# Key sums of an attention kernel: ones loaded in four 32-column groups with the squares moving, then two transposes, in place of 1-column matmuls

## The chip, the cores and the metric

The kernel runs on one core of one Trainium2 chip. The metric is the device time of one execution in microseconds (us). The kernel before takes 1864.04 us, the median of 3 runs (1863.55 to 1865.31). Five engines work side by side, each through its own row of instructions in order: PE (TensorE: matmuls, and PEld its weight loads), DVE (VectorE), ACT (ScalarE), POOL (GpSimd) and SP (the queue that issues most DMAs). They wait for each other by semaphores.

## What is computed

A two-layer block on x (4 batches, 512 rows, 512 columns) and a context (4, 512, 256): a selective scan over the context, a feed-forward layer with quantised activations and ternary weights, a cross attention with 16 heads of 128, and a mixture of experts. The change touches the attention alone:

```
q = (hidden_states @ Wq).reshape(B, Sq, H, D)
k = (encoder_hidden_states @ Wk).reshape(B, Skv, H, D)
v = (encoder_hidden_states @ Wv).reshape(B, Skv, H, D)
q = rmsnorm(q, gq)                 # x * rsqrt(mean(x*x over D) + 1e-5) * g
k = rmsnorm(k, gk)
scores = einsum('bqhd,bkhd->bhqk', q, k) * scale
out = einsum('bhqk,bkhd->bqhd', softmax(scores), v)
```

The norm of the keys needs, for every batch, head and key row, the sum of 128 squares. The keys are made turned (the 128 entries of a head lie on the partitions, the 512 rows along the free axis), so that sum runs over partitions, and TensorE makes it.

## The kernel before

A **unit** is two heads of the keys of one batch; there are 32 (4 batches of 8). For a unit, `k_turned` (PE) makes the turned keys of head h in a `pp` bank (two float32 matmuls, recorded as four passes), and `k_out` (ACT) first squares the bank into a buffer and then copies it, times the gain, for storing; square, copy, square, copy for the two heads. `k_sums` (PE, line 2085) then makes the sums of one head: for each of four blocks of 128 rows it loads the block of squares as the 128x128 operand and moves one column of ones through it, which gives a column of 128 sums in the bank. `k_sums_out` (ACT, line 1073) turns the four columns into mean squares in `ssv_k`. Later POOL raises `ssv_k` to the power -1/2 into `rms_k` (`key_rms`, line 833), many columns at a time, and the exponentials of the attention take `rms_k` as their scale.

float32 matmuls are recorded as two passes, each a weight load and a matmul that follow each other. The two `pp` banks go round: the keys of head 0 and 1, then the sums of head 0 and 1, take bank 0, 1, 0, 1, and each use waits until ACT has emptied the one before it.

The order is written out by hand. The **first part** (up to 220 us) runs the first scan on DVE and makes 16 units beside it, two in each of eight rounds: `y_sum(r, 0)`, the sums of head 0, `y_sum(r, 1)`, the sums of head 1, then the second unit. Then four **turns** follow, one for each batch. A turn has the feed-forward stage and then eight groups of attention. Turns 0 to 2 also prepare the next scan and place two or three units among this work: unit 0 at the start (not in turn 0), unit 1 around `ffn1(1)`, and the late unit before the attention. Turn 3 has no next scan and makes all 8 units of its batch: 0 to 3 at its start in a chain of keys and sums, 4 around `ffn1(1)`, 5 around `ffn2(0)`, 6 around `ffn2_with_turned(1)`, 7 late.

In the feed-forward stage, rows go in four blocks k: `ffn1(k)` on PE (four banks), DVE scales the banks, ACT applies gelu, DVE finds the greatest value and rounds to integers (`qkT_rows`, L1687), PE turns them (`ffn2_turned(k)`), and `ffn2(k)` multiplies. On DVE the scaling of block 1 stands ahead of the greatest value of block 0. After `ffn2(3)` DVE makes mean and variance, POOL the power -1/2 of the variance (`rstd(2, ...)`, line 870), DVE the normalised rows, and `xn_turned` (PE) turns those for the queries. On POOL `key_rms` of the turn (line 869) stands right ahead of that `rstd`.

In the rows below, L1980 is the line of one helper that issues nearly all matmuls; `pp<-ones,...` are the key sums (the squares lie in `qk_rows` or `dsum`), `pp<-ctx_att,...` the turned keys, `px<-w1t` is `ffn1`, `px<-w2t` `ffn2`, `ps<-ident_bf,qkT_rows` `ffn2_turned`, `ps<-ident,hbuf` `xn_turned`, `ps<-xc,ident` and `ps<-arena,ident` `y_sum`. On ACT, L1066 is the square, L1071 the copy, L1079 `k_sums_out`.

Of the kernel before, what the change touches and what calls it, by code (L numbers as in the profile page):

```python
# [17 lines left out]
ACT = mybir.ActivationFunctionType  # L18
# [3 lines left out]
P = 128  # L22
# [85 lines left out]
def program(nc, t):  # L108
    ctx = ExitStack()
    with ctx:  # L110
# [115 lines left out]
        rms = sb("rms", [P, 2, GH, 2])  # L226
        ssv_k = sb("ssv_k", [P, U_ALL * GH * NT])
        rms_k = sb("rms_k", [P, U_ALL * GH * NT])
        k_stage_first = [wo[:, :, :], wq[:].rearrange("p c w -> p (c w)").rearrange("p (h q) -> p h q", h=GH)]
        k_stage_turn = [xnT[:, 0:GH, :], xnT[:, GH:2 * GH, :]]  # L230
        k_stage_late = qT
# [708 lines left out]
        def _(act):  # L940
# [132 lines left out]
            def k_sums_out(n, G, groups, h):  # L1073

                if n == 0:
                    act.wait_ge(const_set, 4)
                bank, at_ = k_at(n, groups, "SS", h)
                act.wait_ge(pp_full[bank], at_)
                nc.scalar.activation(ssv_k[:, bass.ds(G * (GH * NT) + h * NT, NT)], pp[bank][:, 0:NT], ACT.Identity, bias=eps[:, 0:1],  # L1079
                                     scale=1.0 / D).then_inc(pp_drained[bank], 1)  # L1080

            def first_out(n):
                k_out(n, 0, k_stage_first[n % 2], k_sq_first)
# [65 lines left out]
            def turn(b, off, scan):  # L1149
# [43 lines left out]
                gelu(0)  # L1193
                if not scan:
                    kt_out(4)
                gelu(1)
                if scan:
                    scan_b(b + 1, turn_)
                for h in range(GH):
                    kss_out(1 if scan else 4, h)  # L1200
                hq_out(0)
                if not scan:
                    kt_out(5)
# [10 lines left out]
                hq_out(2)  # L1214
                if not scan:
                    kss_out(6, 0)
                    kss_out(6, 1)
                if scan:
                    softplus_abs(turn_)
                hq_out(3)  # L1220
                if scan:
                    softplus_exp(b + 1)
                    softplus_ln(b + 1)
                kt_out(late_unit(scan))

                def xn_out():
                    for i in range(2):
                        act.wait_ge(k_stored[i], stored_by(units_after(b) - 1, i))
                    for k in range(NT):
                        bank, full, drained, n = at(turn_, ("AP", 0), k)  # L1230
                        act.wait_ge(full, n)
                        nc.scalar.activation(xnT[:, :, k * P:(k + 1) * P], bank.rearrange("p (c q) -> p c q", c=NC), ACT.Copy).then_inc(drained, 1)  # L1232

                def group(g):
# [59 lines left out]
                            decay(b + 1, g, i)  # L1294

                    if is_first(g):
                        for h in range(GH):
                            kss_out(late_unit(scan), h)
                        xn_out()
# [678 lines left out]
        def _(pe):  # L1978
# [106 lines left out]
            def k_sums(n, groups, k_sq, h):  # L2085

                bank, at_ = k_at(n, groups, "SS", h)
                pe.wait_ge(pp_drained[bank], at_)
                pe.wait_ge(k_squares, n * GH + h + 1)
                for k in range(NT):  # L2090
                    m = mm(pp[bank][:, k:k + 1], k_sq[:, h, k * P:(k + 1) * P], ones[:, 0:1], True, True)
                m.then_inc(pp_full[bank], 1)

            pe.wait_ge(const_set, 1)
            for _ in range(14):
# [55 lines left out]
            def turn(b, off, scan):  # L2151
# [85 lines left out]
                if not scan:  # L2237
                    kt(4, 0)
                    kt(4, 1)
                ffn1(1)  # L2240
                if scan:
                    scan_b(b + 1, turn_)
                for h in range(GH):
                    kss(1 if scan else 4, h)
                ffn1_with_turned(2, 0)
                if not scan:
                    kt(5, 0)
# [3 lines left out]
                ffn2(0, 0, 2)  # L2251
                if scan:
                    scan_c(b + 1, turn_, range(1, 2))
                ffn2(0, 2, 4)
                if not scan:
                    kss(5, 0)
                    kss(5, 1)
                if scan:
                    scan_c(b + 1, turn_, range(2, EC))
# [4 lines left out]
                ffn2_with_turned(1)  # L2264
                if not scan:
                    kss(6, 0)
                    kss(6, 1)
                ffn2_with_turned(2)
                ffn2(3, 0, 4)
                for h in range(GH):  # L2270
                    kt(late_unit(scan), h)

                def xn_turned():
                    for k in range(NT):
# [35 lines left out]
                def group(g):  # L2310
# [54 lines left out]
                            m.then_inc(px_full[bank], 1)  # L2365

                    if is_first(g):
                        for h in range(GH):
                            kss(late_unit(scan), h)
                        xn_turned()  # L2370
                        wait_drained(pe, turn_, ("AP", 0), range(2, 4))
                        q_rows(0)
                        q_rows(1)
# [270 lines left out]
```

## Time and profile before

| | |
|---|---|
| median of 3 runs | 1864.04 us |
| the profiled execution: its span from first to last instruction | 1866.0 us |
| PE busy | 1779.9 us, 95% of the span |
| DVE busy | 1206.6 us, 65% |
| ACT busy | 1086.9 us, 58% |
| POOL busy | 258.6 us, 14% |

The profile gives the profiled execution by its span alone, which is 1.96 us above the median of the timed runs. Matmuls are pipelined and their ends are modelled, so times between starts say more than the busy share. A row of the timeline gives its start, its length, the engine, the line, the operation, its result and operands and the number of instructions merged; in brackets stands how long the engine sat idle before and who released it.

### The profile page before, as it was taken

The numbers are of one execution on the slowest core, as the hardware profiler recorded it, in microseconds if no ns is written. First come the engines' busy times: TensorE is split into PE (matmuls) and PEld (weight loads), VectorE is DVE, ScalarE is ACT, GpSimd is POOL, SyncE is SP. The second block draws the span as 40 slices with busy tenths as digits, with TensorE's granted clock in tenths as the row PEclk, the third lists the DMA queues.
The fourth block names the chain that finished last, engine by engine and source line by source line (L and its number), as shares of the span: only waits on it lengthen the run. The fifth ranks groups of instructions, "written<-read, shape, count | busy, mean of one in ns | idle before, by whom it ended". The sixth has DMA issues, their size and how long they took to land.

```text
span 1866.0 us, 26239 instructions
## 1 busy us (share of the span) xinstructions
PE 1779.9 (95%) x8434; PEld 1139.2 (61%) x8434; DVE 1206.6 (65%) x1549; ACT 1086.9 (58%) x2450; POOL 258.6 (14%) x250
## 2 busy tenths in 40 slices
PE   8899999999999999999999999998899999988998
PEld 4455545767765476767645676775457767644553
DVE  6999778977785798777678977776442010114542
ACT  5767458766754785666657765664445545445450
POOL 0002011100100020000101100010031101105570
PEclk9999999999999999999999999999899999998999
DMA  7355312333221232323122233323134342401535
GB/s 228 100 170 160 111 42 68 96 86 100 79 84 63 63 97 85 84 80 106 57 86 69 80 90 83 91 79 119 46 130 85 70 87 67 85 26 68 153 122 178
DMA packets 112891, 176.03 MB, mean 94 GB/s; under 512 B 11936, under 2 KB 64416, under 8 KB 112304
## 3 DMA queue, kind: packets, MB, share of 16 engines
q1 hardware_dynamic: 97776, 157.20, 27.9%
q0 software_dynamic: 14224, 16.28, 4.2%
q10 hardware_dynamic: 816, 1.57, 0.3%
q8 instruction: 45, 0.74, 0.2%
q14 instruction: 30, 0.25, 0.0%
HBM read 146.29 MB, written 35.02 MB: 97 GB/s over the span
## 4 chain that ended last, share of the span: by engine, by line
PE 80%; DVE 9%; ACT 6%; issue 3%; POOL 1%; ACTq 0%; DVEq 0%; POOLq 0%
PE ps L1980 28%; PE pp L1980 18%; PE px L1980 17%; PE pd L1980 6%; PE po L1980 5%; DVE arena L1516 3%; DVE arena L1508 2%; PE pp L2336 1%; ACT hbuf L1277 1%; PE pd L2307 1%; PE po L2307 1%; DVE arena L1527 1%; DVE fsc L1680 1%; PE ps L2176 1%; POOL xg_dram L903 0%
## 5 line engine op out<-in xcount | busy, mean ns | idle before, releaser
L1516 DVE TENSOR_TENSOR_SCAN arena<-arena 128x512 f32<-128x512 f32 x256 | 292.3, 1204 | 0.7
L1277 ACT ACTIVATE hbuf<-ps,shift,rms_k 128x512 f32<-128x512 f32 x256 | 198.5, 777 | 123.3 <-PE ps L1980 115.7
L1980 PE MATMUL ps<-qkT_rows 128*128 128x512 f32 x512 | 250.7, 601 | 6.7 <-ACT hbuf L1277 2.8
L1980 PE MATMUL pp<-wq,xnT 128*128 128x256 f32 x1024 | 231.2, 379 | 2.9 <-issue 2.9
L1980 PEld LDWEIGHTS pp<-wq,xnT 128*128 128x128 f32 x1024 | 189.9, 190 | 26.9 <-ACT xnT L1232 3.6
L831 POOL TENSOR_TENSOR rms<-ssv,minus_half 128x4 f32<-128x4 f32 x64 | 79.6, 1244 | 860.3 <-ACT ssv L1253 860.3
L1016 ACT ACTIVATE arena<-arena,a_neg 128x512 f32<-128x512 f32 x256 | 163.7, 722 | 0.0
L1980 PEld LDWEIGHTS po<-v_ext,hbuf 128*128 128x128 f32 x768 | 105.9, 191 | 61.2 <-issue 61.2
L1980 PEld LDWEIGHTS ps<-qkT_rows 128*128 128x128 f32 x512 | 82.2, 190 | 83.6 <-ACT hbuf L1277 58.2
L1508 DVE TENSOR_TENSOR arena<-arena,bc 128x2048 f32<-128x2048 f32 x56 | 126.3, 2287 | 6.7 <-issue 5.6
L1735 DVE TENSOR_TENSOR xc<-xc,px 128x512 f32<-128x512 f32 x64 | 43.4, 677 | 134.2 <-PE px L1980 134.2
L1980 PE MATMUL px<-wo,oT 128*128 128x512 f32 x256 | 121.8, 596 | 6.0 <-issue 6.0
L1527 DVE TENSOR_TENSOR arena<-arena,bc 128x2048 f32<-128x2048 f32 x52 | 118.7, 2282 | 0.0
L1271 ACT ACTIVATE qkT_rows<-pp 128x512 f32<-128x512 f32 x64 | 37.9, 597 | 137.4 <-PE pp L2336 137.4
L1980 PE MATMUL ps<-wo,oT 128*128 128x512 f32 x256 | 115.7, 592 | 0.0
L1980 PE MATMUL ps<-wv,ctx_att 128*128 128x256 f32 x512 | 115.7, 379 | 0.0
L1534 DVE TENSOR_TENSOR arena<-arena 128x2048 f32<-128x2048 f32 x48 | 110.0, 2292 | 5.2 <-ACT arena L1008 1.8
L1980 PE MATMUL pd<-v_ext,hbuf 128*128 128x129 f32 x768 | 106.7, 275 | 0.0
L1980 PE MATMUL po<-v_ext,hbuf 128*128 128x129 f32 x768 | 106.5, 275 | 0.0
L1980 PEld LDWEIGHTS ps<-wv,ctx_att 128*128 128x128 f32 x512 | 97.3, 190 | 13.2
L1980 PE MATMUL px<-v_ext,hbuf 128*128 128x129 f32 x512 | 99.0, 275 | 0.0
L1980 PE MATMUL pp<-ctx_att,wk 128*128 128x512 f32 x200 | 96.5, 625 | 1.0 <-issue 0.7
(341 smaller groups left out, 3027.0 us busy)
## 6 DMA issues: line engine op xcount, KB each, us to landing
bc<-bc_dram SPq DMA_DIRECT2D x56, 512.0 KB, 5.5
wo<-in_Wo SPq DMA_DIRECT2D x32, 512.0 KB, 3.6
wq<-in_Wq SPq DMA_DIRECT2D x32, 512.0 KB, 3.6
qkT_rows<-kt_dram SPq DMA_DIRECT2D x32, 512.0 KB, 4.5
hbuf<-in_w SPq DMA_DIRECT2D x8, 1024.0 KB, 9.4
wv<-in_Wv SPq DMA_DIRECT2D x32, 256.0 KB, 2.9
wk<-in_Wk SPq DMA_DIRECT2D x25, 256.0 KB, 3.0
kt_dram<-xnT SPq DMA_DIRECT2D x12, 512.0 KB, 3.3
```

Source lines behind the costliest of these rows:

```text
L831: nc.gpsimd.tensor_tensor(rms[:, j], ssv[:, j], half, ALU.pow).then_inc(rms_done, 1)
L1016: nc.scalar.activation(dA[i][:, e], delta[:, e], ACT.Exp, scale=a_neg[:, e, bass.ds(g * GH + i, 1)]).then_inc(exp_done[i], 1)
L1271: nc.scalar.activation(qT[:, h], pp[bank][:], ACT.Copy).then_inc(pp_drained[bank], 1)
L1277: nc.scalar.activation(pT[:, h, k], ps[s_use % 2][:], ACT.Exp, bias=shift[:, 0:1], scale=rms_k[:, bass.ds(G * (GH * NT) + (h * NT + k), 1) ...
L1508: V.tensor_tensor(hb[i], du, bc_i[:, 0:1, :].broadcast_to((P, EC, L)), ALU.mult).then_inc(dbu_done[i], 1)
L1516: V.tensor_tensor_scan(hb[i][:, e], dA[i][:, e], hb[i][:, e], 0.0, ALU.mult, ALU.add).then_inc(scan_done[i], 1)
L1527: V.tensor_tensor(dst, hb[i], bc_i[:, 1:2, :].broadcast_to((P, EC, L)), ALU.mult).then_inc(hc_done[i], 1)
L1534: V.tensor_tensor(u, u, hb[i], ALU.add).then_inc(y_added, 1)
L1680: V.tensor_reduce(fsc[:, 1, 0, k:k + 1], hbuf[:, k % 2], AX.X, ALU.max, apply_absolute_value=True).then_inc(hq_step, 1)
L1735: V.tensor_tensor(xc[:, k], xc[:, k], px[bank][:], ALU.add).then_inc(px_drained[bank], 1)
L1980: return nc.tensor.matmul(out, lhsT, rhs, start=first, stop=last, **kw)
L2307: m = nc.tensor.transpose(o_bank[h][:, k * P:(k + 1) * P], o_rows[:, h, k], ident[:])
```

## The change

The sums of both heads of a unit are made in one step, and turned in a second one.

- Step h = 0, PE: four matmuls with 32 columns of `ones` as loaded operand, each at a column group of its own of the array (tile positions 0, 32, 64, 96), and 256 columns of squares moving. Group x gives the sums of 256 rows, repeated on its 32 partitions. It waits for both squares of the unit. ACT copies the 128x256 result into the new buffer `k_rows`.
- Step h = 1, PE: two transposes of 128x128 of `k_rows`; they wait for that copy as well as for their own bank. ACT takes one column of each group of 32, 128x8 in all, into `ssv_k`.
- Places: around `ffn1(1)`, `ffn2(0)`, `ffn2_with_turned(2)` and `xn_turned` the two steps are set apart, with other work of PE and ACT between them. In the first part, and in the chain at the start of turn 3, they stay where the two halves were.

```diff
 def k_sums_out(n, G, groups, h):                                   # ACT
-    nc.scalar.activation(ssv_k[:, bass.ds(G * (GH * NT) + h * NT, NT)], pp[bank][:, 0:NT], ACT.Identity, bias=eps[:, 0:1],
-                         scale=1.0 / D).then_inc(pp_drained[bank], 1)
+    if h == 0:
+        nc.scalar.activation(k_rows[:], pp[bank][:, 0:2 * P], ACT.Copy).then_inc(pp_drained[bank], 1)
+    else:
+        src = pp[bank][:, 0:2 * P].rearrange("p (t x w) -> p x t w", t=2, w=P // 4)[:, :, :, 0]
+        nc.scalar.activation(ssv_k[:, bass.ds(G * (GH * NT), GH * NT)].rearrange("p (x t) -> p x t", t=2), src, ACT.Identity,
+                             bias=eps[:, 0:1], scale=1.0 / D).then_inc(pp_drained[bank], 1)
...
 def k_sums(n, groups, k_sq, h):                                    # PE
     pe.wait_ge(pp_drained[bank], at_)
-    pe.wait_ge(k_squares, n * GH + h + 1)
-    for k in range(NT):
-        m = mm(pp[bank][:, k:k + 1], k_sq[:, h, k * P:(k + 1) * P], ones[:, 0:1], True, True)
-    m.then_inc(pp_full[bank], 1)
+    if h == 0:
+        pe.wait_ge(k_squares, n * GH + GH)
+        for x in range(4):
+            rows = slice(x * (P // 4), (x + 1) * (P // 4))
+            m = mm(pp[bank][rows, 0:2 * P], ones[:, 0:P // 4], k_sq[:, x // 2, (x % 2) * 2 * P:(x % 2 + 1) * 2 * P], True, True,
+                   tile_position=(0, x * (P // 4)))
+        m.then_inc(pp_full[bank], 1)
+    else:
+        bank_of_rows, drained = k_at(n, groups, "SS", 0)
+        pe.wait_ge(pp_drained[bank_of_rows], drained + 1)
+        for t in range(2):
+            m = nc.tensor.transpose(pp[bank][:, t * P:(t + 1) * P], k_rows[:, t * P:(t + 1) * P], ident[:])
+        m.then_inc(pp_full[bank], 1)
...
-                ffn1(1)                                            # PE, a turn
+                ffn1(1, range(0, 2))
+                kss(1 if scan else 4, 0)
+                ffn1(1, range(2, HG))
                 if scan:
                     scan_b(b + 1, turn_)
-                for h in range(GH):
-                    kss(1 if scan else 4, h)
+                kss(1 if scan else 4, 1)
...
+                if not scan:
+                    kss(5, 0)
                 ffn2(0, 2, 4)
                 if not scan:
-                    kss(5, 0)
                     kss(5, 1)
...
                     kss(6, 0)
+                ffn2_with_turned(2)
+                if not scan:
                     kss(6, 1)
-                ffn2_with_turned(2)
...
-                        for h in range(GH):
-                            kss(late_unit(scan), h)
-                        xn_turned()
+                        kss(late_unit(scan), 0)
+                        xn_turned(range(0, 2))
+                        kss(late_unit(scan), 1)
+                        xn_turned(range(2, NT))
```

ACT's row is cut in the same way. PE around `ffn1(1)` in turns 0 to 2, before:

```order
L1980 MATMUL px<-w1t,v_ext 128x512 x8
L1980 MATMUL pp<-ctx_att,wk 128x512 x4
L1980 MATMUL px<-w1t,v_ext 128x512 x24
L1980 MATMUL ps<-arena,xpT 48x256 x8
L1980 MATMUL pp<-ones,qk_rows 128x1 x8
L2176 MATMUL ps<-ident_bf,qkT_rows 128x128 x8
```

and now (the shapes are those of the result; 32x256 is one column group):

```order
L1987 MATMUL px<-w1t,v_ext 128x512 x8
L1987 MATMUL pp<-ctx_att,wk 128x512 x4
L1987 MATMUL px<-w1t,v_ext 128x512 x16
L1987 MATMUL pp<-qk_rows,ones 32x256 x4
L1987 MATMUL px<-w1t,v_ext 128x512 x8
L1987 MATMUL ps<-arena,xpT 48x256 x8
L2107 MATMUL pp<-ident,k_rows 128x128 x2
L2192 MATMUL ps<-ident_bf,qkT_rows 128x128 x8
```

The first step moved ahead of the last two banks of `ffn1(1)`; the second stands where both halves stood.

ACT in turn 3, from the gelu of block 3 (L1161, then L1166) to the sums of the late unit, before:

```order
L1161 ACTIVATE hbuf<-hbuf 128x2048
L1156 ACTIVATE qk_rows<-ps,minus_bits 128x512 x4
L1079 ACTIVATE ssv_k<-pp,eps 128x4 x2
L1156 ACTIVATE qk_rows<-ps,minus_bits 128x512 x4
L1066 ACTIVATE dsum<-pp 128x512
L1071 ACTIVATE qkT_rows<-pp,kgain 128x512
```

and now:

```order
L1166 ACTIVATE hbuf<-hbuf 128x2048
L1161 ACTIVATE qk_rows<-ps,minus_bits 128x512 x4
L1081 ACTIVATE k_rows<-pp 128x256
L1161 ACTIVATE qk_rows<-ps,minus_bits 128x512 x4
L1084 ACTIVATE ssv_k<-pp,eps 128x8
L1067 ACTIVATE dsum<-pp 128x512
```

The instruction that writes `ssv_k` for unit 6 moved behind the last four copies `qk_rows<-ps`.

PE at the start of turn 3, from the keys of unit 0's second head, before:

```order
L1980 MATMUL pp<-ctx_att,wk 128x512 x2
L1980 MATMUL pp<-ones,qk_rows 128x1 x4
L1980 MATMUL pp<-ctx_att,arena 128x512 x2
L1980 MATMUL pp<-ones,qk_rows 128x1 x4
L1980 MATMUL pp<-ctx_att,arena 128x512 x2
```

and now:

```order
L1987 MATMUL pp<-ctx_att,wk 128x512 x2
L1987 MATMUL pp<-qk_rows,ones 32x256 x4
L1987 MATMUL pp<-ctx_att,arena 128x512 x2
L2107 MATMUL pp<-ident,k_rows 128x128 x2
L1987 MATMUL pp<-ctx_att,arena 128x512 x2
```

Nothing moved here; the first step now follows the keys of the second head, whose squares it needs.

## Rows read from the trace of the kernel before

**Rows 1.** The page's part 4: the chain that ended last, shares by engine.

```profile
PE 80%; DVE 9%; ACT 6%; issue 3%; POOL 1%; ACTq 0%; DVEq 0%; POOLq 0%
```

**Rows 2.** Two windows: busy time of PE, PEld, DVE, ACT, POOL; PE's clock; DMA.

```profile
100.00:150.00 50.00, 46.36 (x243) 27.53 (x244) 49.26 (x39) 35.80 (x66) 0.00 (x0) 1.00 0.64 191
1310.00:1340.00 30.00, 25.65 (x124) 14.12 (x123) 12.22 (x17) 14.17 (x21) 0.00 (x0) 0.77 0.09 36
```

**Rows 3.** Timeline of PE, turn 0, around unit 1's sums.

```profile
254.34 3.65 PE L1980 MATMUL ps<-arena,xpT 128*48 128x256 f32 x16
257.92 1.95 PE L1980 MATMUL pp<-ones,qk_rows 128*128 128x1 f32 x16
259.73 0.61 PE L2176 MATMUL ps<-ident_bf,qkT_rows 128*128 128x128 bf16 x8
```

**Rows 4.** Timeline of PE, the start of turn 1: float32 transposes, unit 0's sums.

```profile
576.90 1.04 PE L2033 MATMUL px<-ident,arena 128*128 128x128 f32 x8
...
581.09 0.95 PE L1980 MATMUL pp<-ones,qk_rows 128*128 128x1 f32 x8
581.90 3.68 PE L1980 MATMUL ps<-dsum,ipT 128*128 128x512 f32 x8
```

**Rows 5.** Groups by line and shape, PE: float32 matmuls of 256 columns; count, then busy, mean ns.

```profile
L1980 PE MATMUL ps<-arena,xpT 128*48 128x256 f32 x64 | 14.6, 381 | 1.7 <-ACT arena L954 1.7
```

**Rows 6.** Timeline of ACT: squares of second heads, one sums copy, the last rounding.

```profile
296.32 0.59 ACT L1066 ACTIVATE qk_rows<-pp 128x512 f32<-128x512 f32 x1
...
1291.04 0.60 ACT L1066 ACTIVATE qk_rows<-pp 128x512 f32<-128x512 f32 x1 [3.02 <-PE pp L1980]
...
1292.10 0.27 ACT L1079 ACTIVATE ssv_k<-pp,eps 128x4 f32<-128x4 f32 x1
...
1326.67 0.60 ACT L1066 ACTIVATE dsum<-pp 128x512 f32<-128x512 f32 x1
...
1366.78 2.58 ACT L1156 ACTIVATE qk_rows<-ps,minus_bits 128x512 bf16<-128x512 int16 x4 [1.71 <-PE ps L2176]
```

**Rows 7.** Timeline of PE: first part's end, late unit, turn 3's units 0, 4, 5, 7.

```profile
192.09 1.98 PE L1980 MATMUL ps<-xc,ident 128*128 128x512 f32 x4 [0.52 <-DVE xc L1527]
...
298.46 4.02 PE L1980 MATMUL ps<-ident,hbuf 128*128 128x128 f32 x32
...
1290.84 0.95 PE L1980 MATMUL pp<-ones,qk_rows 128*128 128x1 f32 x8
1292.51 1.96 PE L1980 MATMUL pp<-ctx_att,arena 128*128 128x512 f32 x4 [0.73 <-ACT ssv_k L1079]
1294.30 0.95 PE L1980 MATMUL pp<-ones,qk_rows 128*128 128x1 f32 x8
1295.70 1.95 PE L1980 MATMUL pp<-ctx_att,arena 128*128 128x512 f32 x4 [0.45 <-ACT ssv_k L1079]
...
1324.92 3.77 PE L1980 MATMUL px<-w1t,v_ext 128*128 128x512 bf16 x16
...
1333.69 1.03 PE L2176 MATMUL ps<-ident_bf,qkT_rows 128*128 128x128 bf16 x8 [3.32 <-DVE qkT_rows L1687]
...
1352.29 1.89 PE L1980 MATMUL px<-w1t,v_ext 128*128 128x512 bf16 x8 [0.96 <-DVE hbuf L1675]
...
1378.84 4.02 PE L1980 MATMUL ps<-ident,hbuf 128*128 128x128 f32 x32
```

**Rows 8.** Timeline of DVE: turn 0, block 0 of the feed-forward; turn 3, the norm.

```profile
255.11 2.28 DVE L1680 TENSOR_REDUCE fsc<-hbuf 128x1 f32<-128x2048 f32 x1
258.06 1.29 DVE L1687 TENSOR_SCALAR qkT_rows<-hbuf,fsc 128x2048 f32<-128x2048 f32 x1
...
1377.41 1.91 DVE L1560 TENSOR_SCALAR hbuf<-xc,ln_r,ln_nm 128x512 f32<-128x512 f32 x4
```

**Rows 9.** Timeline of POOL in turn 3: the keys' power, then the norm's.

```profile
1365.22 9.26 POOL L840 TENSOR_TENSOR rms_k<-ssv_k,minus_half 128x56 f32<-128x56 f32 x1 [10.86 <-ACT ssv_k L1079]
1376.17 1.01 POOL L825 TENSOR_TENSOR ln_r<-ln_ve,minus_half 128x4 f32<-128x4 f32 x1 [1.70 <-DVE ln_ve L1545]
```

More of the change, by code:

```diff
@@ L228, in program @@
         rms_k = sb("rms_k", [P, U_ALL * GH * NT])
+        k_rows = sb("k_rows", [P, 2 * P])
         k_stage_first = [wo[:, :, :], wq[:].rearrange("p c w -> p (c w)").rearrange("p (h q) -> p h q", h=GH)]
@@ L1195, in turn @@
                     kt_out(4)
+                kss_out(1 if scan else 4, 0)
                 gelu(1)
@@ L1198, in turn @@
                     scan_b(b + 1, turn_)
-                for h in range(GH):
-                    kss_out(1 if scan else 4, h)
+                kss_out(1 if scan else 4, 1)
                 hq_out(0)
@@ L1216, in turn @@
                     kss_out(6, 0)
-                    kss_out(6, 1)
                 if scan:
@@ L1220, in turn @@
                 hq_out(3)
+                if not scan:
+                    kss_out(6, 1)
                 if scan:
@@ L1224, in turn, with xn_out @@
                 kt_out(late_unit(scan))
-                def xn_out():
+                def xn_out(ks):
                     for i in range(2):
                         act.wait_ge(k_stored[i], stored_by(units_after(b) - 1, i))
-                    for k in range(NT):
+                    for k in ks:
                         bank, full, drained, n = at(turn_, ("AP", 0), k)
@@ L1296, in group @@
                     if is_first(g):
-                        for h in range(GH):
-                            kss_out(late_unit(scan), h)
-                        xn_out()
+                        kss_out(late_unit(scan), 0)
+                        xn_out(range(0, 2))
+                        kss_out(late_unit(scan), 1)
+                        xn_out(range(2, NT))
                         if scan:
@@ L2088, in k_sums @@
                 pe.wait_ge(pp_drained[bank], at_)
-                pe.wait_ge(k_squares, n * GH + h + 1)
-                for k in range(NT):
-                    m = mm(pp[bank][:, k:k + 1], k_sq[:, h, k * P:(k + 1) * P], ones[:, 0:1], True, True)
-                m.then_inc(pp_full[bank], 1)
+                if h == 0:
[11 more added lines that the diff above has]
+                    m.then_inc(pp_full[bank], 1)
             pe.wait_ge(const_set, 1)
@@ L2239, in turn @@
                     kt(4, 1)
-                ffn1(1)
+                ffn1(1, range(0, 2))
+                kss(1 if scan else 4, 0)
+                ffn1(1, range(2, HG))
                 if scan:
                     scan_b(b + 1, turn_)
-                for h in range(GH):
-                    kss(1 if scan else 4, h)
+                kss(1 if scan else 4, 1)
                 ffn1_with_turned(2, 0)
@@ L2266, in turn @@
                     kss(6, 0)
+                ffn2_with_turned(2)
+                if not scan:
                     kss(6, 1)
-                ffn2_with_turned(2)
                 ffn2(3, 0, 4)
@@ L2271, in turn, with xn_turned @@
                     kt(late_unit(scan), h)
-                def xn_turned():
-                    for k in range(NT):
+                def xn_turned(ks):
+                    for k in ks:
                         pe.wait_ge(apn, NT * b + k + 1)
@@ L2367, in group @@
                     if is_first(g):
-                        for h in range(GH):
-                            kss(late_unit(scan), h)
-                        xn_turned()
+                        kss(late_unit(scan), 0)
+                        xn_turned(range(0, 2))
+                        kss(late_unit(scan), 1)
+                        xn_turned(range(2, NT))
                         wait_drained(pe, turn_, ("AP", 0), range(2, 4))
```

## The prediction

> **What bounds the kernel now.** I read the chain of waits first: PE carries 80% of it, DVE 9%, ACT 6% [rows 1]. So the time moves where PE's own stream gets longer or shorter, or where PE waits. The windows say where that does not hold: in the first part DVE is busy 49.26 of 50 us at full PE clock [rows 2], so 16 of the 32 units lie beside a busy DVE and their price on PE does not count, but for what follows DVE's last release. The other 16 units lie in the turns. I went through each of their places in the timeline and asked what PE waits for there.
>
> **The prices.** Before, the sums of both heads take 1.81 us in PE's stream with the switch of shape ahead of them (257.92 to 259.73 [rows 3]), those of one head without it 0.81 (581.09 to 581.90 [rows 4]).
>
> The first step is eight recorded passes of 256 moving columns. The nearest row is the 48-partition matmul of 256 columns: sixteen passes take 3.65 us and one is 0.38 long [rows 3, 5], so passes start (3.65 - 0.38) / 15 = 0.218 us apart. From that group to the next is 3.58 us (254.34 to 257.92 [rows 3]), 0.09 above 16 x 0.218 = 3.49: leaving a smaller tile costs 0.09, and I take the same for entering one. What no row of before shows is whether four column groups run beside each other. In PE's stream the first step then costs 5 x 0.218 + 0.18 = 1.27 us (8: 1.92; 2: 0.62), after a wait, which hides the entry, 1.18 (1.83; 0.53). Each pass time more or less is 0.218 on every path below.
>
> The Trainium skill, "TensorE: Matmul & The Clock Gate", Part 3, says that matmuls on different tiles start within about 4 ns of each other while order of the program is kept, and gives 2.38 times for three column tiles. By it and two passes for each tile the sum would be the +12.5 below; by the distance that the row shows, with nothing side by side, +23.5. No row of before shows two tiles at once.
>
> The second step is two float32 transposes; eight take 1.04 us [rows 4], so 0.26. On ACT the copy of 128x256 lies between 0.27 us (128x4) and 0.60 (128x512) [rows 6]; I take the middle, 0.43. From ACT's end to PE's start is 0.14 (1292.10 + 0.27 to 1292.51 [rows 6, 7]), from the end of PE's stream to ACT's start 0.20 (1290.84 to 1291.04 [rows 6, 7]).
>
> In PE's stream alone a unit goes from 1.62 us to 1.27 + 0.26 = 1.53: nearly nothing. The places decide. The sums below are for s = 5, in brackets for 8 and 2.
>
> 1. **End of the first part.** After PE is released at 192.09 [rows 7] two first steps and one second stand on the path in place of three halves: 2 x 1.27 + 0.26 - 3 x 0.81 = +0.4 (+1.7; -0.9).
>
> 2. **Unit 1 in turns 0 to 2.** The first step moves ahead of the last banks of `ffn1(1)`, so DVE scales block 1 later by 1.27, and with it come the reduce and the rounding of block 0, which stand behind on DVE (255.11, and 258.06 + 1.29 = 259.35 [rows 8]). PE starts `ffn2_turned(0)` at 259.73 [rows 3]: it had 0.38 to spare. What PE saves behind `ffn1(1)` does not help, since DVE is late next. 3 x (1.27 - 0.38) = +2.7 (+4.6; +0.7).
>
> 3. **The late unit in turns 0 to 2.** The first step waits for the second square: 296.32 + 0.59 + 0.14 = 297.05 [rows 6]; with 1.18 and the 0.26 of the second step PE is as far as before at 298.46 [rows 7], +0.03 each: +0.1 (+2.0; -1.9).
>
> 4. **Unit 0 in turns 1 and 2.** The first half used to run while ACT squared the second head. Now PE waits 0.20 + 0.60 + 0.14 = 0.94 for that square [rows 6], so the first step is 0.94 + 1.18 - 0.81 = +1.31; the second is 0.26 - 0.81 = -0.55. The matmuls behind it at 581.90 [rows 4] start later by the sum: 2 x 0.76 = +1.5 (+2.8; +0.2).
>
> 5. **Units 0 to 3 of turn 3.** Here keys and sums alternate and PE waits for ACT at each [rows 7]. From the first half to the next keys it is 1.67 now (1290.84 to 1292.51); it becomes the wait 0.94, the passes 1.09, 0.20, the copy 0.43, and 0.14 = 2.80: +1.13. From the second half it is 1.40 (1294.30 to 1295.70); it becomes 0.26 + 0.20 + 0.27 + 0.14 = 0.87: -0.53. Three units give 3 x 0.60, the last, which no keys follow, 0.76 as in paragraph 4: +2.6 (+5.2; 0.0). The copy's bounds move this by 3 x 0.17 = 0.5 either way.
>
> 6. **Unit 4.** Its first step stands inside `ffn1(1)`, but its square ends at 1326.67 + 0.60 [rows 6], so PE can go on at 1327.41, while half of `ffn1(1)` is over at 1324.92 + 3.77 / 2 = 1326.80 [rows 7]. The second half starts at 1327.41 + 1.18 = 1328.59 instead, and DVE behind it is the one that PE waits for, 3.32 us, at 1333.69 [rows 7]: +1.8 (+2.4; +1.1).
>
> 7. **Unit 5** moves ahead of half of `ffn2(0)`, and of the `ffn1` that follows. PE waits 0.96 for DVE at 1352.29 [rows 7], so what DVE gets later comes back whole: +1.3 (+1.9; +0.6).
>
> 8. **Unit 6, by way of POOL.** ACT writes `ssv_k` for unit 6 behind the four copies of the last rounding now, at 1366.78 + 2.58 + 0.27 = 1369.63 [rows 6], where before POOL could start the keys' power at 1365.22 [rows 9]. POOL's row has the norm's power behind that one: 1369.63 + 9.26 + 1.01 = 1379.90 in place of 1376.17 + 1.01 = 1377.18 [rows 9], 2.72 later. DVE's first normalised block, 1377.41 + 1.91 / 4 = 1377.89 [rows 8], comes at 1380.61, and PE starts `xn_turned` at 1380.75 in place of 1378.84 [rows 7]; the second step of unit 7 now stands inside it. 1.91 + 0.26 = +2.2 (+2.8; +1.5).
>
> The sum is 0.4 + 2.7 + 0.1 + 1.5 + 2.6 + 1.8 + 1.3 + 2.2 = **+12.5 us** (with two decimals kept), for s = 8 **+23.5**, for s = 2 **+1.4**. The profiled execution of before has a span of 1866.0, 1.96 above the median of 1864.04; so 1878.5 by span, and 1876.5 for a median.
>
> **Rivals.** *No overlap, s = 8.* All float32 groups in the trace start their passes one behind the other, at the distance of a whole pass [rows 3]. For it speaks that no row shows anything else; against it, that in every row the next pass uses the columns of the one before, which the four groups do not. The change would then not do what it says. 1864.0 + 23.5 = 1887.5.
>
> *Full overlap, s = 2.* If the hardware interleaves the two passes of the four groups, +1.4 gives 1865.4, no change to speak of: what the stream gains, the waits at units 0, 4 and 6 take back. For it: the groups use disjoint columns and disjoint output partitions. Against it: the two passes of a matmul are issued one behind the other. The Trainium skill, "TensorEngine Tiling (Array Packing)", Performance Considerations, promises up to four times for just this swap of the loaded and the moving operand with four column tiles; that is this rival, and no row of before bears it out or excludes it.
>
> *Faster, by the clock.* Between 1310 and 1340, behind the chain of units 0 to 3, the granted clock is 0.77 on average [rows 2]. With the two levels 1.2 and 2.4 GHz that is 0.46 x 30 = 13.8 us at the lower one, in which full clock would save up to 6.9. PE came there from waits for ACT and one-column passes [rows 7]. If the 256-column passes kept the clock up through that stretch, and the groups run together, the time is 1865.4 - 6.9 = 1858.5. It decides from 5.1 of the 6.9 us on (1.4 to be made up and 3.7 to be seen). Against it: paragraph 5 makes the waits of that chain longer, and the largest wait in the stretch, 3.32 for DVE [rows 7], stays. The clock may as well fall in another place; I take 3 us either way for that.
>
> **How the numbers follow.** A measurement of this kernel can tell about 0.2%, 3.7 us, from no change. Chances: five pass times 0.37, no overlap 0.23, full overlap 0.25, the clock 0.15. The first two are slower (0.60). Full overlap with its 3 us lies in 1862 to 1868, most of it within 0.2%, and I put 0.01 of it to slower and 0.03 to faster: slower 0.61, same 0.21, faster 0.18. The forecast is the likeliest case, 1876.5. The range leaves out most of the clock's case and little of the upper one: 1862, the lower end of full overlap, to 1888.
>
> **What would show it.** In the trace after: the starts of the eight passes of a first step, 0.22 us apart for no overlap, every second pair together for five, all close for two, and with it the time from the first to whatever follows (1.1, 1.75 or 0.44 us, and the switch). PE should wait some 0.9 us for ACT's second square at unit 0 and through turn 3's chain; it should wait for DVE at `ffn2_turned(0)` in turns 0 to 2, where it did not; POOL should start the keys' power of turn 3 near 1369.6 plus what has come before, and DVE the norm behind it; two transposes should take 0.2 to 0.3 us. The forecast is wrong if the passes overlap otherwise, if DVE has more to spare in paragraph 2 than the 0.38 that I read from turn 0 alone, or if the granted clock between 1310 and 1340 is no longer near 0.77.

## The result and the profile after

Over eleven runs each on the same chip the changed kernel takes 1867.86 us (1865.57 to 1871.13) and the kernel before 1863.55 (1861.15 to 1866.41): a ratio of 1.0018, with a 95% interval of 1.0010 to 1.0027. A second comparison (below) gave 1.0026 (1.0013 to 1.0039). So the change costs 3 to 5 us, on the edge of what can be told from no change. The forecast was 1876.5, 8.6 us too slow; the time lies in the range. The profiled execution of the changed kernel has a span of 1864.6 us, shorter than the 1866.0 of before: a first hint that two single profiles differ by chance as much as by the change.

The chain that ended last, shares by engine, after [rows 1]:

```profile
PE 79%; DVE 10%; ACT 6%; issue 3%; POOL 1%; DMA 0%; ACTq 0%; DVEq 0%; SPq 0%; POOLq 0%
```

PE is still the bound, with one point moved to DVE. Timeline of PE after, turn 0 (unit 1, then the late unit), turn 1 (unit 0) and turn 3, to be held against [rows 3, 4, 7]:

```profile
248.42 3.85 PE L1987 MATMUL px<-w1t,v_ext 128*128 128x512 bf16 x16
252.20 0.64 PE L1987 MATMUL pp<-qk_rows,ones 128*32 128x256 f32 x8
252.77 1.90 PE L1987 MATMUL px<-w1t,v_ext 128*128 128x512 bf16 x8
...
259.66 0.62 PE L2192 MATMUL ps<-ident_bf,qkT_rows 128*128 128x128 bf16 x8 [1.04 <-DVE qkT_rows L1694]
...
290.97 3.60 PE L1987 MATMUL pp<-ctx_att,wk 128*128 128x512 f32 x8
295.55 0.64 PE L1987 MATMUL pp<-qk_rows,ones 128*32 128x256 f32 x8 [0.99 <-ACT qk_rows L1067]
296.48 2.05 PE L1987 MATMUL ps<-ident,hbuf 128*128 128x128 f32 x16 [0.29 <-DVE hbuf L1567]
...
301.27 4.99 PE L1987 MATMUL pp<-wq,xnT 128*128 128x256 f32 x22 [0.73 <-issue]
...
577.77 1.88 PE L1987 MATMUL pp<-ctx_att,wk 128*128 128x512 f32 x4
...
584.54 0.38 PE L2107 MATMUL pp<-ident,k_rows 128*128 128x128 f32 x2
584.76 3.60 PE L1987 MATMUL ps<-dsum,ipT 128*128 128x512 f32 x8
588.20 4.02 PE L1987 MATMUL ps<-arena,bc 128*128 128x512 f32 x9
...
1287.85 1.88 PE L1987 MATMUL pp<-ctx_att,wk 128*128 128x512 f32 x4
1290.51 0.64 PE L1987 MATMUL pp<-qk_rows,ones 128*32 128x256 f32 x8 [0.78 <-ACT qk_rows L1067]
1291.73 1.96 PE L1987 MATMUL pp<-ctx_att,arena 128*128 128x512 f32 x4 [0.58 <-ACT k_rows L1081]
...
1313.41 3.63 PE L1987 MATMUL px<-w1t,v_ext 128*128 128x512 bf16 x15
...
1330.28 1.03 PE L2192 MATMUL ps<-ident_bf,qkT_rows 128*128 128x128 bf16 x8 [4.78 <-DVE qkT_rows L1694]
...
1349.25 1.89 PE L1987 MATMUL px<-w1t,v_ext 128*128 128x512 bf16 x8 [2.44 <-DVE hbuf L1682]
...
1369.00 3.60 PE L1987 MATMUL pp<-ctx_att,arena 128*128 128x512 f32 x8
...
1377.03 2.95 PE L1987 MATMUL ps<-ident,hbuf 128*128 128x128 f32 x16 [3.02 <-DVE hbuf L1567]
...
1383.45 6.71 PE L1987 MATMUL pp<-wq,xnT 128*128 128x256 f32 x30 [0.73 <-issue]
```

Three things are to be seen. A first step of eight passes lasts 0.64 us, and what follows it starts 0.57 after the step's own start (252.20 to 252.77): two pass times and a little, not five. The second step costs 0.22 (584.54 to 584.76), and a unit in PE's stream went from 1.62 to 0.79. And every wait that the prediction named is there: for the second square (0.78 to 0.99), for DVE after `ffn1(1)` (1.04, where there was none), for DVE in turn 3 (4.78 and 2.44 in place of 3.32 and 0.96 [rows 7]), and 3.02 at the norm. The last comes by way of POOL, whose timeline after answers to [rows 9]:

```profile
1365.97 9.26 POOL L841 TENSOR_TENSOR rms_k<-ssv_k,minus_half 128x56 f32<-128x56 f32 x1 [14.66 <-ACT ssv_k L1084]
1375.19 1.01 POOL L826 TENSOR_TENSOR ln_r<-ln_ve,minus_half 128x4 f32<-128x4 f32 x1
```

The norm's power has no idle time ahead of it: it stood behind the keys' power, where before POOL waited 1.70 for DVE.

### The profile page after: what moved, and what is told of

It is laid out like the page before. It is cut to its first block, busy times and chain, and to the rows that moved or that the text cites. A ratio compares the mean times of both kernels' runs of the same rounds, so it can differ in the third digit from the quotient of the medians.

```text
span 1864.6 us, 25831 instructions
## 1 busy us (share of the span) xinstructions
PE 1748.0 (94%) x8210; PEld 1090.0 (58%) x8242; DVE 1206.5 (65%) x1549; ACT 1091.3 (59%) x2450; POOL 257.6 (14%) x250
## 4 chain that ended last, share of the span: by engine, by line
PE 79%; DVE 10%; ACT 6%; issue 3%; POOL 1%; DMA 0%; ACTq 0%; DVEq 0%; SPq 0%; POOLq 0%
PE ps L1987 28%; PE px L1987 17%; PE pp L1987 17%; PE pd L1987 6%; PE po L1987 5%; DVE arena L1523 2%; PE pp L2355 1%; DVE arena L1515 1%; ACT hbuf L1283 1%; DVE fsc L1687 1%; PE pd L2326 1%; PE po L2326 1%; ACT arena L1017 1%; DVE arena L1534 1%; PE ps L2192 1%
## 5 line engine op out<-in xcount | busy, mean ns | idle before, releaser
L1987 PEld LDWEIGHTS pd<-v_ext,hbuf 128*128 128x128 f32 x768 | 96.1, 192 | 0.0
```

The lines of the kernel that those rows point to most:

```text
L1987: return nc.tensor.matmul(out, lhsT, rhs, start=first, stop=last, **kw)
```

## The experiments

Ratios are to the kernel before, measured beside each on the same chip; "the changed kernel" stands at 1.0018.

**The kernel before once more.** No edit.

> The kernel before, unchanged: what a comparison of equal kernels shows, and which of the stretches at a lower granted clock belong to the kernel. If the 13.6 us at the lower clock between 1310 and 1340 us belong to the kernel before, they are in this profile again; if they are chance, they are fewer or elsewhere, and the time differs from the profile of before by about half of what is missing. Ratio to the kernel before: 1.000.

Measured: ratio 0.9999 (0.9988 to 1.0009); the span of its profile is 1860.8, 5.2 below the profile of before. Two windows of it, columns as in [rows 2]:

```profile
1310.00:1340.00 30.00, 25.58 (x132) 13.86 (x131) 15.69 (x23) 15.32 (x24) 0.00 (x0) 0.94 0.09 36
1365.00:1390.00 25.00, 23.54 (x123) 17.70 (x121) 11.09 (x29) 10.14 (x35) 9.17 (x5) 1.00 0.50 174
```

and the same two of the changed kernel:

```profile
1310.00:1340.00 30.00, 23.18 (x116) 11.11 (x119) 15.72 (x23) 15.28 (x24) 0.00 (x0) 0.94 0.09 36
1365.00:1390.00 25.00, 20.44 (x100) 14.71 (x99) 11.10 (x29) 7.29 (x21) 11.24 (x3) 0.93 0.49 169
```

The 0.77 of [rows 2] was chance: the same kernel also runs this stretch at 0.94, as the changed one does. The difference of 0.17 is 10.2 us at the lower clock; half of that, 5.1 us, is nearly the whole difference of the spans, as expected. This profile, not the first, is the one to hold the changed kernel against. Between 1365 and 1390 the changed kernel falls to 0.93 where the kernel before has 1.00. Timeline of PE of this run, the places that answer to the rows above:

```profile
248.41 5.74 PE L1980 MATMUL px<-w1t,v_ext 128*128 128x512 bf16 x24
...
259.46 0.61 PE L2176 MATMUL ps<-ident_bf,qkT_rows 128*128 128x128 bf16 x8
...
290.75 3.60 PE L1980 MATMUL pp<-ctx_att,wk 128*128 128x512 f32 x8
...
301.48 4.77 PE L1980 MATMUL pp<-wq,xnT 128*128 128x256 f32 x21 [0.73 <-issue]
...
577.64 1.88 PE L1980 MATMUL pp<-ctx_att,wk 128*128 128x512 f32 x4
...
588.01 2.31 PE L1980 MATMUL ps<-arena,bc 128*128 128x512 f32 x5
...
1288.81 1.88 PE L1980 MATMUL pp<-ctx_att,wk 128*128 128x512 f32 x4
...
1314.40 3.84 PE L1980 MATMUL px<-w1t,v_ext 128*128 128x512 bf16 x16
...
1330.29 1.03 PE L2176 MATMUL ps<-ident_bf,qkT_rows 128*128 128x128 bf16 x8 [3.32 <-DVE qkT_rows L1687]
...
1348.61 1.89 PE L1980 MATMUL px<-w1t,v_ext 128*128 128x512 bf16 x8 [0.96 <-DVE hbuf L1675]
...
1375.16 4.02 PE L1980 MATMUL ps<-ident,hbuf 128*128 128x128 f32 x32
1379.92 6.28 PE L1980 MATMUL pp<-wq,xnT 128*128 128x256 f32 x28 [0.73 <-issue]
```

The distances between the same instructions of the two kernels are the price of each place; they stand in the next section.

**All four matmuls in one column group.**

```diff
-                    src = pp[bank][:, 0:2 * P].rearrange("p (t x w) -> p x t w", t=2, w=P // 4)[:, :, :, 0]
+                    src = pp[bank][:, 0:2 * P].rearrange("p (t w x) -> p x t w", t=2, w=P // 4)[:, :, :, 0]
...
-                        rows = slice(x * (P // 4), (x + 1) * (P // 4))
+                        y = 0
+                        rows = slice(y * (P // 4), (y + 1) * (P // 4))
...
-                               tile_position=(0, x * (P // 4)))
+                               tile_position=(0, y * (P // 4)))
```

> All four matmuls of a first step go to column group 0 and to the same rows of the bank, so only one quarter of the key sums is right; nothing else changes. Theory 1 (the groups run side by side, and two pass times are all that a first step costs): eight passes in a row, 0.218 us apart, the step 1.3 us longer in PE's stream, and by the places of the prediction (s = 8 less s = 2) 22 us more than the changed kernel, about 1890 us. Rival (the waits for ACT and DVE around the steps hide the passes, so the overlap is worth little): less than 5 us more.

Measured: 1891.02 us, ratio 1.0133 (1.0111 to 1.0155), 0.0115 above the changed kernel, or 21 us. The step of turn 0 (timeline of PE):

```profile
259.38 1.91 PE L1987 MATMUL pp<-qk_rows,ones 128*32 128x256 f32 x8
```

From the first pass's start to the last's it is 1.91 - 0.38 = 1.53 = 7 x 0.218. The 21 us agree with the 22 by which the prediction's sum for s = 8 stands above that for s = 2, so the overlap is what keeps the changed kernel's steps short. Theory 1 holds.

The copy to `ssv_k` takes four columns of that group, as only its rows are written; the two kernels below do the same.

**Two column groups, alternating.**

```diff
-                        rows = slice(x * (P // 4), (x + 1) * (P // 4))
+                        y = x % 2
+                        rows = slice(y * (P // 4), (y + 1) * (P // 4))
...
-                               tile_position=(0, x * (P // 4)))
+                               tile_position=(0, y * (P // 4)))
```

> The four matmuls of a first step go to column groups 0, 1, 0, 1, two to each, over the same rows; half of the key sums is right. Theory 1 (the time of a step is that of the group with the most passes): four pass times in place of two, 0.44 us more for a step, and by the prediction's 3.7 us for each pass time 7.4 us more than the changed kernel, about 1874 by the times of before of these runs. Rival (all that matters is whether any two run together): as the changed kernel, or as the kernel with one group, 26 us above the kernel before.

Measured: 1872.57 us, ratio 1.0042 (1.0027 to 1.0057), 0.0024 or 4.5 us above the changed kernel (7.4 expected). The step of turn 0:

```profile
251.75 1.06 PE L1987 MATMUL pp<-qk_rows,ones 128*32 128x256 f32 x8
```

1.06 - 0.38 = 0.68 is three distances of 0.22: four pass times, as Theory 1 says. The time grew less than by 3.7 us for each pass time; the interval leaves that open, but only just.

**Two column groups, in pairs.**

```diff
-                        y = x % 2
+                        y = x // 2
```

> The four matmuls of a first step go to column groups 0, 0, 1, 1, over the same rows; half of the key sums is right. It differs from the kernel with groups 0, 1, 0, 1 by the order alone. Theory A (all first passes stand ahead of all second passes, and passes start in that order, each when its group is free): starts at 0 (group 0), 1 (groups 0 and 1), 2 (1 and 0), 3 (0 and 1), 4 (1): five pass times. Theory B (a pass starts as soon as its group is free, whatever stands ahead of it): pairs at 0, 1, 2, 3: four. Theory C (the prediction's: both passes of a matmul in a row, in the order of the program): starts of group 0 at 0 to 3, of group 1 at 3 to 6: seven.

Measured, one run: 1871.05 us. Its step of turn 0:

```profile
251.07 1.06 PE L1987 MATMUL pp<-qk_rows,ones 128*32 128x256 f32 x8
```

As long as with 0, 1, 0, 1, so four pass times: the starts that Theory B gives, and not the five or seven of A and C. The third matmul as written starts beside the first, though the second has to wait for the first's group. Whether the passes already stand in another order in the engine's queue, or the engine itself lets a pass go ahead, this does not show.

**POOL's order in turn 3.**

```diff
-                key_rms(units_after(b) - 1, b * NG, turn_columns(b))
+                if scan:
+                    key_rms(units_after(b) - 1, b * NG, turn_columns(b))
                 rstd(2, 3 * b + 2)
+                if not scan:
+                    key_rms(units_after(b) - 1, b * NG, turn_columns(b))
```

> The changed kernel, but in turn 3 POOL raises the variance of the norm to its power ahead of the keys' power, not behind it. Theory (paragraph 8: unit 6's later copy to ssv_k makes the keys' power, 9.26 us, end too late for the norm): the norm's power starts at DVE's end, near 1372.1 instead of 1375.2, PE starts xn_turned about 3.0 us earlier, and the kernel is 3.0 us faster than the changed one, 1864.9 us. Rival (that wait is covered by what comes behind it, the DMA or the exponentials' scale): within 0.5 us of the changed kernel.

Measured: 1863.10 us, ratio 0.9992 (0.9981 to 1.0002), 0.0026 or 4.8 us below the changed kernel. Timeline of PE:

```profile
1371.01 3.60 PE L1990 MATMUL pp<-ctx_att,arena 128*128 128x512 f32 x8
1375.39 0.64 PE L1990 MATMUL pp<-dsum,ones 128*32 128x256 f32 x8 [0.78 <-ACT dsum L1070]
1376.03 2.05 PE L1990 MATMUL ps<-ident,hbuf 128*128 128x128 f32 x16
...
1380.82 0.45 PE L1990 MATMUL pp<-wq,xnT 128*128 128x256 f32 x1 [0.73 <-issue]
```

`xn_turned` starts 5.02 us behind the keys, in place of 1377.03 - 1369.00 = 8.03: the 3.0 expected. A further 1.6 came with it: from the start of `xn_turned` to the queries it is now 4.79 (1376.03 to 1380.82), where it was 6.42 (1377.03 to 1383.45), and the granted clock between 1365 and 1390 is 1.00, not 0.93. With the wait for POOL the lower clock went too, so the change in order is worth more than the 3 us of the wait. The same fall is in the second profile of the changed kernel, and in no profile without that wait (last section).

**The new steps in the old places.** The placements in PE's and ACT's rows are those of before; the two functions are the new ones.

```diff
-                ffn1(1, range(0, 2))
-                kss(1 if scan else 4, 0)
-                ffn1(1, range(2, HG))
+                ffn1(1)
                 if scan:
                     scan_b(b + 1, turn_)
-                kss(1 if scan else 4, 1)
+                for h in range(GH):
+                    kss(1 if scan else 4, h)
```

> The new first and second steps, each where the half for the same head stood before; no step is set apart. Theory (with two pass times a step is cheaper than the two halves, and the new places take the gain back through DVE's and POOL's chains): PE waits 0.58 us for the copy between the two steps of a unit, 1.37 us for a unit in place of 1.62; unit 1 -0.26 in each of three turns, unit 6 -0.3, unit 0 +0.13 in two turns, units 4 and 5 and POOL as before: about 1 us below the kernel before, 1862.5, and 4 to 5 us below the changed kernel. Rival (setting the steps apart is what saves time): slower than the changed kernel by the waits of 0.58 at the ten units that were set apart, about 6 us, 1874.

Measured: 1863.02 us, ratio 0.9989 (0.9979 to 0.9998), 5 us below the changed kernel. The rival falls: it was the places that cost, not the steps. Left in the old places the new steps are worth 0.0011, some 2 us, against the kernel before; 1 was expected.

**The places in the feed-forward stage.** Units 1 and 4: first step behind `ffn1(1)`. Unit 5: first step behind `ffn2(0)`, second behind the next `ffn2_turned`.

```diff
-                ffn1(1, range(0, 2))
+                ffn1(1)
                 kss(1 if scan else 4, 0)
-                ffn1(1, range(2, HG))
...
-                if not scan:
-                    kss(5, 0)
                 ffn2(0, 2, 4)
                 if not scan:
-                    kss(5, 1)
+                    kss(5, 0)
```

> The changed kernel, but the first steps of units 1 and 4 stand behind ffn1(1), not inside it, unit 5's first step behind ffn2(0), not inside it, and its second behind the next ffn2_turned. Theory (there DVE's chain is late next, and a step ahead of its input delays the chain by the step's whole length): unit 4 -1.2 us, unit 5 -0.67, unit 1 -0.2 in each of three turns, together 2.5 us below the changed kernel, 1.0005 of the kernel before. Rival (only POOL's order and the clock make the difference to the kernel before): as the changed kernel, 1.0018.

Measured: 1866.62 us, ratio 1.0007 (0.9998 to 1.0016), as expected; the interval overlaps that of the changed kernel (1.0010 to 1.0027), so the time alone does not quite exclude the rival. In the trace unit 4's place is 1.19 us shorter (from 1320.86 to 1329.63 it is 8.77, in the changed kernel from 1320.32 to 1330.28 it is 9.96) and unit 1's 0.52 in turn 0. Unit 5's place is not shorter. Timeline of PE:

```profile
1329.63 1.03 PE L2192 MATMUL ps<-ident_bf,qkT_rows 128*128 128x128 bf16 x8 [3.42 <-DVE qkT_rows L1694]
...
1349.21 1.89 PE L1987 MATMUL px<-w1t,v_ext 128*128 128x512 bf16 x8 [1.76 <-DVE hbuf L1682]
```

The wait for DVE fell from 2.44 to 1.76, the 0.67 expected, but from the one row to the other it is 19.58, in the changed kernel 18.97 (1330.28 to 1349.25). The granted clock between 1310 and 1340 is 0.83 here and 0.94 there; whether the new place has to do with that was not tested.

**Unit 0 behind the scan's matmuls** (turns 1 and 2).

```diff
                 if b:
                     kt(0, 1)
+                if not scan:
                     kss(0, 0)
...
                     scan_a(b + 1, turn_, 0)
                     if b:
-                        kss(0, 1)
+                        kss(0, 0)
                     scan_a(b + 1, turn_, 1)
+                    if b:
+                        kss(0, 1)
```

> The changed kernel, but in turns 1 and 2 unit 0's first step stands behind the first part of the next scan's matmuls, its second behind the second part. Theory (PE's 0.94 us for the second head's square is a wait that other work can fill): 0.85 us less in each of two turns, 1.7 us below the changed kernel. Rival (the scan's matmuls wait for DVE or a DMA when they come earlier): no difference.

Measured: 1869.00 us, ratio 1.0017 (1.0005 to 1.0028): by the time, no difference. The rival's reason, a wait of the scan's matmuls for DVE or a DMA, is not in the trace, and PE's wait for the square is gone:

```profile
576.84 1.88 PE L1990 MATMUL pp<-ctx_att,wk 128*128 128x512 f32 x4
578.56 3.60 PE L1990 MATMUL ps<-dsum,ipT 128*128 128x512 f32 x8
582.09 0.64 PE L1990 MATMUL pp<-qk_rows,ones 128*32 128x256 f32 x8
...
586.41 6.16 PE L1990 MATMUL ps<-arena,bc 128*128 128x512 f32 x14
```

From the keys to the next group it is 9.57 us (576.84 to 586.41), in the changed kernel 10.43 (577.77 to 588.20): 0.86 in each of two turns. 1.7 us lie inside the interval, so the time alone neither shows nor excludes it.

**All three together:** the diffs of POOL's order, of the feed-forward places and of unit 0.

> POOL's order, the feed-forward places and unit 0's place together. Theory (the losses add up, each on its own wait): 3.0 + 2.5 + 1.7 = 7.2 us below the changed kernel, 0.998 of the kernel before, so faster than both. Rival (they share one wait, or another takes their place): no better than the kernel with POOL's order alone, 0.999.

Measured: 1858.47 us, ratio 0.9964 (0.9952 to 0.9976), and once more beside the next kernel:

> The kernel with all three replacements once more, beside the last one. If its 0.9964 was right: 0.995 to 0.998, and 1.5 to 3.5 us of it more than the 3.7 us that the single replacements add up to.

1857.48 us, ratio 0.9953 (0.9936 to 0.9970). The losses add up: by the two ratios this version is 7 to 9 us faster than the kernel before, and 10 to 14 us faster than the changed kernel. It is more than the 3.7 expected. The 1.6 us of the clock at the norm and the 0.3 more for unit 1 in each of three turns (0.52 in place of 0.2) are 2.5 of that, less the 0.7 of unit 5 that did not come; the rest, 1 to 3 us, is not accounted for; it is about the size of the intervals.

**Old sums in the first part.** The last kernel, with the old bodies of `k_sums` and `k_sums_out` for the 16 units of the first part.

```diff
-                if h == 0:
+                if first_part(n):
+                    pe.wait_ge(k_squares, n * GH + h + 1)
+                    for k in range(NT):
+                        m = mm(pp[bank][:, k:k + 1], k_sq[:, h, k * P:(k + 1) * P], ones[:, 0:1], True, True)
+                    m.then_inc(pp_full[bank], 1)
+                elif h == 0:
```

> The kernel with all three replacements, but the units of the first part make their sums in the old way; the four turns are unchanged. Theory (the new steps make PE less busy and more waiting in the first part, its granted clock falls there between 60 and 200, and DVE is kept waiting): no such fall, the first part ends at 220.6 as in the kernel before in place of 222.5, and the time is up to 2 us below the kernel with all three. Rival (the first part ends where DVE's chain ends either way, and the falls are chance): the first part ends within 0.5 us of the other kernel's, and so does the time.

Measured: 1857.04 us, ratio 0.9957 (0.9941 to 0.9974), and the first part ends at 221.20 where the kernel beside it has 220.77. (The 222.5 of the expectation is the first profile of that same kernel, so its end alone moves by 1.8 us from one profile to the next.) The rival holds for the end and the time: which sums the first part makes shows in neither, though intervals of some 3 us leave room for a small effect. The falls of the clock do not look like chance: between 60 and 200 there is one with the old sums here, three with the new ones beside it, and none in the two profiles of the kernel before.

**The changed kernel once more.**

> The changed kernel once more. Its ratio: 1.0018 within 0.001. Its first part: if the falls of the clock between 60 and 200 belong to the new steps, they are there again.

Measured: 1871.21 us, ratio 1.0026 (1.0013 to 1.0039). The fall of the clock between 60 and 70 is there again (0.83 in both profiles). The other one moved: the first profile has 0.83 between 130 and 140 and 1.00 between 150 and 160, this one 1.00 and 0.83, and a third fall near 90. Its first part ends at 220.6, like that of before.

## Why the prediction was wrong in its size

**The step that failed** is in the prices: "in program order that is 1 + 3 + 1 pass times", the s = 5. Four column groups take two pass times: first passes together, second passes together. Windows of the changed kernel over one first step, instructions on `ones` alone (PE's count is the first in brackets; an instruction counts in each window that it touches):

```profile
252.19:252.23 0.04, 0.03 (x4) 0.04 (x5) 0.00 (x0) 0.00 (x0) 1.00 0.00 0
252.23:252.42 0.19, 0.19 (x4) 0.12 (x8) 0.00 (x0) 0.00 (x0) 1.00 0.00 0
252.42:252.47 0.05, 0.05 (x8) 0.00 (x0) 0.00 (x0) 0.00 (x0) 1.00 0.00 0
```

Four passes start within 0.04 us, none in the next 0.19, four more behind that. With one group the eight stand in a row, with two groups they make four pairs, whichever way the matmuls are written. So the time of a first step is the number of passes in its fullest group. I had put a chance of 0.25 on this case and 0.37 on five. The prediction had the passes start in the order of the program, so that the next group's first pass waited beside the second pass of the group before; in the trace no group waits for another.

The Trainium skill, "TensorE: Matmul & The Clock Gate", Part 3, has matmuls on different tiles start about 4 ns apart and in program order. The first half agrees (four within 0.04 us). With groups 0, 0, 1, 1 the starts are not in the order in which the four matmuls are written; in which order their eight passes stand in the queue is not shown. "TensorEngine Tiling (Array Packing)", Performance Considerations, promises up to four times for the swap; a first step of 0.64 us with four groups against 1.91 with one, 3.0 times, lies within that.

**The places, one by one**, against the second number in the prediction's brackets (s = 2). Measured is the distance between the same instructions in the changed kernel and in the second profile of the kernel before; where a place comes in several turns, one of them is measured and multiplied:

| paragraph | forecast, s = 5 | for s = 2 | measured | from |
|---|---|---|---|---|
| 1 first part | +0.4 | -0.9 | 0.0 | its end at 220.6 in both |
| 2 unit 1, three turns | +2.7 | +0.7 | +0.6 | 3 x (11.24 - 11.05), 248.4 to 259.5 and 259.7 |
| 3 late unit, three turns | +0.1 | -1.9 | -1.3 | 3 x (10.30 - 10.73), keys to queries |
| 4 unit 0, two turns | +1.5 | +0.2 | +0.1 | 2 x (10.43 - 10.37), keys to the scan's next group |
| 5 units 0 to 3, turn 3 | +2.6 | 0.0 | 0.0 | 25.56 and 25.59, to `ffn1(0)` |
| 6 unit 4 | +1.8 | +1.1 | +1.0 | 16.87 - 15.89, to `ffn2_turned(0)` |
| 7 unit 5 | +1.3 | +0.6 | +0.7 | 18.97 - 18.32, to `ffn1(3)` |
| 8 unit 6 and POOL | +2.2 | +1.5 | +1.2 | 27.78 - 26.55, to `xn_turned` |
| sum | +12.5 | +1.4 | +2.3 | |

**What was right** is the working by places: with s = 2, paragraphs 2 and 4 to 7 come out within 0.2 us and paragraph 8 within 0.3, the waits stand where they were put, and each gets shorter when its place is changed. The two steps take half as long in PE's stream as the two halves did, which is worth 0.8 us in each of 16 units, some 13 us, and only the 1.3 us of the late units arrive: DVE's chain takes it at units 1, 4 and 5, ACT's squares and copies at unit 0 and in turn 3's chain, POOL at unit 6.

**Two terms were mis-sized also at s = 2.** Paragraph 1 gave -0.9 for the first part, and it gained nothing. The tail there is not PE's alone. The timeline of DVE in the changed kernel:

```profile
79.20 2.29 DVE L1515 TENSOR_TENSOR arena<-arena,xnT 128x2048 f32<-128x2048 f32 x1 [2.33 <-PE pd L1987]
...
220.65 1.29 DVE L1595 TENSOR_TENSOR arena<-ps,hbuf 128x512 f32<-128x512 f32 x2 [5.89 <-PE pd L1987]
```

and the end in the second profile of before:

```profile
220.58 1.29 DVE L1588 TENSOR_TENSOR arena<-ps,hbuf 128x512 f32<-128x512 f32 x2 [8.39 <-PE pd L1980]
```

DVE waited 2.33 us for PE in a part that I had called DVE's, and waited about that much less at its end, 5.89 us in place of 8.39. The window from 100 to 150 of [rows 2] could not show the wait at 79. It comes with the new steps: with the old sums in the first part it is not there. The lower clock between 60 and 70 is not needed for it, as the kernel with groups 0, 1, 0, 1 waits 2.31 us at the same place and has 1.00 there. That the end does not move was seen; what sets it was not tested further. Paragraph 3 gave -1.9 for the late unit and it brought -1.3: behind the first step PE now waits 0.29 us for DVE's normalised rows, which the chain of paragraph 3 did not contain.

Paragraph 8 added 0.26 for the second step of unit 7 inside `xn_turned`; it is hidden there (4.79 us to the queries with POOL's order changed, 4.76 in the kernel before, 1375.16 to 1379.92).

**What the sum did not contain** is the clock at the norm of turn 3: the same stretch took 6.42 us, 1.6 more. With it the sum is +3.9, between the two measured differences of 3.4 and 4.8 us. Outside these places the two profiles also differ, by 0.3 us more in each of four stretches of attention and by 1.5 us less between 969 and 1001, where only the kernel before falls in clock (0.95 to 1.00); these nearly cancel, so the fit is in part luck.

**The rivals.** That the passes do not overlap is excluded by the kernel with one group. Full overlap is the case that came: 1865.4 by that sum, 1867.86 measured, and the 2.5 us between them are the two terms above (1.5) and the clock at the norm (1.6), less 0.6 by which the other places came out below their forecasts. The clock's case falls: the low clock between 1310 and 1340 in the first profile of before belongs to that execution, not to the kernel.

## What to carry to other kernels

- Matmuls with 32 loaded columns at four column groups cost what the fullest group costs: price them by passes per group. A float32 matmul has two passes, so four groups take two pass times, here 0.44 us for 4 x 256 columns (0.57 to the start of the next matmul).
- A cheaper step saves nothing where it waits for another engine's output or stands ahead of that engine's input. Before a step is set apart, ask at both new places which engine is late next; putting it behind the late engine's input, other work of PE into its wait, and the short power ahead of the long one on POOL, turned a loss of 3 to 5 us into a gain of 7 to 9.
- Take a second profile of the unchanged kernel before a stretch of low clock is read as the kernel's own.

## What the runs showed of the hardware that was not expected

- Matmuls written 0, 0, 1, 1 over two column groups run as four pairs, as long as 0, 1, 0, 1 (1.06 us both).
- A lower clock came with a wait of PE for the norm of 2.6 to 3.0 us: in the six profiles that have it (the changed kernel twice, the two kernels with two groups, the feed-forward places, unit 0) the granted clock between 1365 and 1390 is 0.86 to 0.93; in the seven without a wait there (the kernel before twice, POOL's order, the old places, all together twice, the old sums in the first part) it is 1.00. The kernel with one group waits 1.77 us there, later in its span, and its clock between 1395 and 1420 is 1.00. In the changed kernel the lower clock cost 1.6 us on top of the wait.
- Two profiles of one kernel differ by 5.2 us in span (1866.0 and 1860.8), while the medians agree to 0.0001.
